# Low parts of the second-stage weights made on VectorE in place of GpSimd, and the norm weight applied while wo is rounded

## Chip, cores and metric

One core of one Trainium2 chip runs the kernel. The metric is the device time of one execution in microseconds. All times below are of the kernel before the change; times inside the execution come from one profiled execution and count from its first instruction.

## What is computed

The input `x` is 2 sequences of 2048 tokens with 512 features. The layer adds a gated recurrent mixer and then a linear layer with low-rank experts:

```
xn = layernorm(x)
i  = silu(xn @ Wi) * sigmoid(-(xn @ Wf));   a = sigmoid(xn @ Wf)
o  = scan over time of  o[t] = a[t] * o[t-1] + i[t]
g  = xn @ Wg
x1 = x + (o * rsqrt(mean(o*o) + eps) * g_norm_weight * silu(g)) @ Wo
x2 = layernorm(x1)
logits = x2 @ gate_w.T;  the two best of 8 experts, weights by softmax, times 16
out = x1 + x2 @ W.T + sum over experts of weight * ((x2 @ A.T) @ B.T)
```

`g_norm_weight` has one value per feature of `o`, which is a row of `Wo`; it can therefore be multiplied into `Wo`.

## The kernel before

**Two-part numbers.** Every product on TensorE (lines 836 to 842) is three matmuls of rounded operands: high by high, high by low, low by high. For each operand, ScalarE copies it into a rounded type (the high part) and another engine subtracts that from the original (the low part). This holds for activations in every block and once, at the start, for the weights. The weights are ten groups (lines 237 to 256), each loaded into a buffer that is free at the time: group 0 to 2 are the first chunk's f, i and g weights, then G1, G2, G3 are the projection weights of chunks 1 to 3 (1536 columns each), G_FFN0 and G_FFN1 the two halves of `wffn` = W, A and gate_w side by side (1296 columns each), G_WO is `wo` (2048 columns) and G_B is `wb` (512 columns). The buffer of G_FFN0 and of G_FFN1 is the same one (`xn`).

**Blocks and steps.** The tokens are cut into 8 blocks of 512, alternately of the one and of the other sequence. A step (`flow`, line 212) takes three blocks: `prev`, whose second half (experts, output) is done; `now`, whose projections, scan and attention output are done; `nxt`, whose first layernorm is prepared. In the first step `prev` is None. Each engine has a program of its own in a fixed order; semaphores join them.

**One step.** For each chunk c of 128 features TensorE runs the projections f, i and g (12 matmuls each). ScalarE takes sigmoids (`forget`, `put`, `output_gate`), squares and high parts. VectorE runs, per chunk, `silu_i`, `scan` (a multiply at line 605, the scan at 610), `gated` (617, 619, 624) and `og_lo` (628). Projection i of a chunk waits until `silu_i` of the chunk before has emptied its bank. Behind the four chunks VectorE transposes the squares (683), reduces them (688, `partial_sums`), and TensorE sums them over partitions (939) in the middle of the first attention output (line 949).

**The next block's layernorm.** VectorE's `norm1_stats(nxt)` makes means and variances, GpSimd takes the power -1/2 (343), VectorE's `norm1_send` transposes them (569). SyncE then runs `broadcast_stats`: four small writes into DRAM (276), a wait, and one load that spreads them over all partitions (278). GpSimd's `centre` (351) subtracts the mean in four passes, VectorE's `norm1_apply` (575) multiplies, ScalarE's `t1_hi` (411) and VectorE's `t1_lo` (584) split. TensorE's projection f of chunk 0 takes the four parts as they come. Behind that stands `residual` on VectorE (703), with the second layernorm, and then `silu_i` of the next step's chunk 0.

**Weights in the first step.** VectorE makes the low parts of groups 1, 2, G1, G2 and G3 (545). GpSimd makes those of group 0, G_FFN0, G_WO, G_FFN1 and G_B (364), and multiplies the raw `wo` by the norm weight before that, in four passes (361), so that ScalarE's rounding of `wo` (one pass of 2048 columns, line 401) waits for them.

**SyncE's queue.** All DMAs are issued by SyncE in program order. Its part ahead of the first step ends with

```
load_group(G_WO)
sp.wait_ge(s_wlo_pool, 2)
load_group(G_FFN1)
```

and the first instruction of its first step is the wait for the statistics in `broadcast_stats(nxt)`.

Of the kernel before, what the change touches and what calls it, by code (L numbers as in the profile page):

```python
# [33 lines left out]
def hgrn_lora_moe(nc, x_in, xT_in, gn_in, wproj_in, wo_in, wffn_in, wb_in, out):  # L34
# [28 lines left out]
    with ctx:  # L63
# [6 lines left out]
        def sem(name):  # L70
            return ctx.enter_context(nc.semaphore(name))
# [105 lines left out]
        s_out = [sem("out0_stored"), sem("out1_stored")]  # L177
        s_const = sem("constants_made")
        s_ident, s_quads = sem("ident_zeroed"), sem("quads_made")
        s_gnw = sem("wo_scaled")  # L180
        s_table = sem("sigmoid_table_loaded")
        s_whi, s_wlo, s_wlo_pool = sem("weights_hi"), sem("weights_lo"), sem("weights_lo_by_pool")

# [71 lines left out]
        group(4, flat(wffn_in[:, hi_half, :]), flat(wffn_h[:, hi_half, :]), flat(wffn_l[:, hi_half, :]))  # L255
        group(3, wb_in, wb_h[:, :], wb_l[:, :])

        AFTER = {G3: 2, G_WO: G3}
        s_stage = [sem(f"weights{g}_loaded") for g in range(len(GROUPS))]
        BY_POOL = (0, G_FFN0, G_WO, G_FFN1, G_B)  # L260

        block = ctx.enter_context(nc.Block())

        @block.sync
        def _(sp):
            def load_x(b):
                sp.dma_start(x[b.par][:, :, :], x_v[b.par, b.tb]).then_inc(s_x[b.par], 16)

            def load_xT(b):
                sp.dma_start(xT[:, :, :], xT_v[b.par, b.tb]).then_inc(s_xT, 16)  # L270

            def broadcast_stats(b):

                sp.wait_ge(s_stT, b.j)
                for q in range(NSQ):
                    sp.dma_start(stats_row[:, q * SQ:(q + 1) * SQ], stats1T[q * SQ:q * SQ + 2 * NT, :]).then_inc(s_row, 16)
                sp.wait_ge(s_row, NSQ * 16 * b.j)
                sp.dma_start(stats_bc[:, :, :, :].rearrange("p n s t -> p (n s t)"),
                             stats_row.rearrange("c t -> (c t)").partition_broadcast(P)).then_inc(s_bc, 16)

            def store_out(b):
                for n in range(NT):
                    sp.wait_ge(s_ob, NT * b.j + n + 1)
                    sp.dma_start(out[b.par, bass.ds(b.tb * TOK + n * P, P), :], out_tile(b, n)).then_inc(s_out[n % 2], 16)

            def load_x_tile(n):
                sp.dma_start(x[0][:, n, :], x_v[0, 0][:, n, :]).then_inc(s_xt[n], 16)

            def load_group(g):
                if g in AFTER:  # L290
                    sp.wait_ge(s_wlo, AFTER[g])
                sp.dma_start(GROUPS[g][1], GROUPS[g][0]).then_inc(s_stage[g], 16)

            load_x_tile(0)
            load_x_tile(1)
            load_group(0)
            load_x_tile(2)
            load_x_tile(3)
            for g in (1, 2, G1, G2):
                load_group(g)  # L300
            sp.dma_start(gn[:, :], gn_in).then_inc(s_gn, 16)
            load_group(G_B)
            load_group(G3)
            sp.wait_ge(s_t1, NT)
            load_group(G_FFN0)
            sp.wait_ge(s_wlo, G1)
            load_x(Block(1, 1, 0))
            sp.wait_ge(s_wlo, G2)
            load_xT(Block(1, 1, 0))
            load_group(G_WO)  # L310
            sp.wait_ge(s_wlo_pool, 2)
            load_group(G_FFN1)

            def step(prev, now, nxt):
                if prev is not None and nxt is not None:
                    sp.wait_ge(s_x1, NT * now.j)
                    load_x(nxt)
                    sp.wait_ge(s_t1lo, NK * now.j + NK)
                    load_xT(nxt)
                if nxt is not None:  # L320
                    broadcast_stats(nxt)
                if prev is not None:
                    store_out(prev)

            flow(sp, step)
            store_out(LAST)
            for i in range(2):
                sp.wait_ge(s_out[i], NBLK * NT // 2 * 16)

        @block.gpsimd  # L330
        def _(pool):
# [18 lines left out]
                    part = xT[:, k, :].rearrange("p (n t) -> p n t", t=P)  # L350
                    nc.gpsimd.tensor_tensor(part, part, stats_bc[:, :, 0, :], ALU.subtract).then_inc(s_cen, 1)  # L351

            def split_weights(g):
                _, raw, hi, lo, _ = GROUPS[g]
                if g == G_WO:

                    pool.wait_ge(s_stage[g], 16)
                    pool.wait_ge(s_gn, 16)
                    for k in range(NK):
                        part = raw[:, k * D:(k + 1) * D]  # L360
                        nc.gpsimd.tensor_scalar(part, part, gn[:, k:k + 1], 1.0, ALU.mult, ALU.mult).then_inc(s_gnw, 1)
                    pool.wait_ge(s_gnw, NK)
                pool.wait_ge(s_whi, g + 1)
                nc.gpsimd.tensor_tensor(lo, raw, hi.bitcast(F32), ALU.subtract).then_inc(s_wlo_pool, 1)

            for n in range(NT):
                pool.wait_ge(s_ve1, n + 1)
                nc.gpsimd.tensor_tensor(mv1[:, n, 1:2], ve1[:, n:n + 1], minus_half[:, 0:1],
                                        ALU.pow).then_inc(s_rstd1, 1)
                if n == 1:  # L370
                    split_weights(0)

            split_weights(G_FFN0)
            split_weights(G_WO)

            def step(prev, now, nxt):
                if nxt is not None:
                    norm1(nxt)
                if prev is None:
                    split_weights(G_FFN1)  # L380
                    split_weights(G_B)
                if nxt is not None:
                    centre(nxt)
                pool.wait_ge(s_ms, NSQ * (now.j + 1))
# [9 lines left out]
        def _(act):  # L394
            def split_weights(g):
                _, raw, hi, _, _ = GROUPS[g]
                if g == G_WO:
                    act.wait_ge(s_gnw, NK)
                else:
                    act.wait_ge(s_stage[g], 16)  # L400
                nc.scalar.activation(hi, raw, ACT.Copy).then_inc(s_whi, 1)

            def first_t1_hi(n):
                act.wait_ge(s_t1, n + 1)
# [90 lines left out]
            def step(prev, now, nxt):  # L495
# [3 lines left out]
                moves = prev is not None and not transposed_by_pe(prev)  # L499
                for c in range(NK):  # L500
                    forget(now, c)
                    if prev is None and c > 0:
                        split_weights((G_FFN0, G_WO, G_FFN1)[c - 1])
                    if moves and c < 2:
                        x2_moves(prev, c, (0, 1))
                    put(now, c)
# [1 line left out]
                        x2_moves(prev, c, (2, 3))  # L508
                    if prev is None and c == 0:
                        split_weights(G3)  # L510
                    if prev is None and c == 3:
                        split_weights(G_B)
                    output_gate(now, c)
# [16 lines left out]
                if nxt is not None:  # L530
                    for k in range(NK):
                        t1_hi(now, nxt, k)
                if prev is not None:
                    act.wait_ge(s_hw, prev.j + 1)

# [5 lines left out]
        def _(dve):  # L541
            def split_weights(g):
                _, raw, hi, lo, _ = GROUPS[g]
                dve.wait_ge(s_whi, g + 1)
                nc.vector.tensor_tensor(lo, raw, hi.bitcast(F32), ALU.subtract).then_inc(s_wlo, 1)

            def norm1_stats(b):

# [164 lines left out]
            def norm2_apply(b, n):  # L713

                by_pe = transposed_by_pe(b)
                if n == 0:
                    if is_block(b, 0):
                        dve.wait_ge(s_wlo_pool, len(BY_POOL))
                    elif is_block(b, 1):
                        dve.wait_ge(s_t2, NT)  # L720
                    else:
                        dve.wait_ge(s_x2mv, MOVES * (b.j - 1))
# [47 lines left out]
            def step(prev, now, nxt):  # L770
# [2 lines left out]
                    split_weights(G2)  # L773
                for c in range(NK):
                    silu_i(now, c)
                    if c == 2 and prev is not None and nxt is not None:
                        norm1_send(nxt)
                    scan(now, c)
                    if prev is not None and c == 3:
# [3 lines left out]
                        t2_lo(prev, 3)  # L783
                    if prev is None and c == 0:
                        split_weights(G3)
                    gated(now, c)
                    if is_block(prev, 0) and c == 0:
                        t2_lo(prev, 0)
# [1 line left out]
                    og_lo(now, c)  # L790
                    if prev is not None and not transposed_by_pe(prev) and c < 2:
                        x2_lo(prev, c)
                    if c == 1 and nxt is not None:
                        norm1_stats(nxt)
                    if c == 2 and prev is not None:
                        expert_inputs(prev)
                    if c == 2 and prev is None:
                        norm1_send(nxt)
                squares_transposed(now)
                if prev is not None:  # L800
                    partial_sums(now)
                for n in range(NT):
                    if nxt is not None:
                        norm1_apply(nxt, n)
                    if prev is None and n == 0:
                        partial_sums(now)
                    if prev is not None:
                        final(prev, n, bank_e2(n))
                    if nxt is not None and n > 0:
# [2 lines left out]
                        mean_square(now)  # L812
                if nxt is not None:
                    t1_lo(nxt, NK - 1)
                residual(now, 0)
                for n in range(1, NT):
                    residual(now, n)
# [17 lines left out]
        def _(pe):  # L835
# [49 lines left out]
            def expert_first(b, n):  # L885
# [2 lines left out]
                if n < 3:  # L888
                    pe.wait_ge(s_x1, NT * b.j + n + 2)
                if n == 0 and is_block(b, 0):  # L890
                    pe.wait_ge(s_wlo_pool, len(BY_POOL))
                terms = [(x2T_h[:, k, tok(n)], x2T_l[:, k, tok(n)], wffn_h[:, k, HALF:FW], wffn_l[:, k, HALF:FW])
                         for k in range(NK)]
                product(bank_e1(n)[:, 0:HALF], terms).then_inc(s_e1, 1)
# [54 lines left out]
            def first_attention_out(b):  # L949

                def terms(n, ks):
                    return [(ogT_h[:, k, tok(n)], ogT_l[:, k, tok(n)], wo_h[:, k, :], wo_l[:, k, :]) for k in ks]
                pe.wait_ge(s_wlo_pool, 3)
                pe.wait_ge(s_oglo, NK - 1)
                for n in range(NT):
                    product(bank_wo(n)[:, :], terms(n, range(NK - 1)), stop=False)
# [95 lines left out]
```

## Time and profile before

| | |
|---|---|
| median of 3 runs | 559.64 us |
| lowest and highest run | 558.13 and 560.25 us |
| span of the profiled execution, first to last instruction | 554.3 us |
| TensorE busy | 523.1 us, 94% |
| VectorE busy | 444.6 us, 80% |
| ScalarE busy | 245.7 us, 44% |
| GpSimd busy | 102.5 us, 18% |
| mean granted TensorE clock | 0.988 |

The profile gives the profiled execution's span; its own time on the device's clock is not recorded beside it, and the median of the runs is 5.4 us above the span. In the rows PE is TensorE, DVE VectorE, ACT ScalarE, POOL GpSimd and SPq SyncE's queue. L605 is line 605 of the kernel. A duration includes the time in which an instruction that has been started stands still inside its engine. Busy shares are averages over the span; the first block, in which weights are split and no second half of an earlier block is at work, is read by itself from the timeline.

### The profile page before, as it was taken

The page shows a single profiled execution, that of the slowest core. Times are in us where ns is not written, and L with a number is a line of the kernel's source. Part 1 is how long each engine was busy: PE and PEld are TensorE (multiplying, and loading weights), DVE is VectorE, ACT ScalarE, POOL GpSimd, SP SyncE. Part 2 cuts the span into 40 slices and gives each one's busy share as a digit, 9 for nine tenths or more (in the row PEclk, how much of TensorE's full clock was granted, in tenths as well). Part 3 has the DMA queues.
Part 4 walks back from the last instruction along what each step waited for, and adds up shares of the span by engine and source line. Part 5 has one row for each costly group of instructions (what it writes and reads, how often), then busy time and mean ns, then how long its engine had stood idle before and what let it go on. Part 6 is the DMA issues. An engine that isn't in the chain of part 4 may idle for free.

```text
span 554.3 us, 7449 instructions
## 1 busy us (share of the span) xinstructions
PE 523.1 (94%) x2598; PEld 444.0 (80%) x2598; DVE 444.6 (80%) x872; ACT 245.7 (44%) x504; POOL 102.5 (18%) x103
## 2 busy tenths in 40 slices
PE   8988799999997999989999899998999999999997
PEld 7867588898786987878879788788887888878887
DVE  7798999897489975899758997689866898577573
ACT  5643234322953239532594317923079321973020
POOL 3085520312003120031100321031200402000110
PEclk9998899999998999999999999998999999999999
DMA  7911040122101231012401024010140110000202
GB/s 265 330 51 39 0 152 2 40 76 91 61 3 38 77 111 42 1 39 76 151 0 38 0 76 151 0 38 27 50 153 0 39 45 32 2 0 2 76 2 76
DMA packets 15644, 33.96 MB, mean 61 GB/s; under 512 B 1664, under 2 KB 1664, under 8 KB 15488
## 3 DMA queue, kind: packets, MB, share of 16 engines
q1 hardware_dynamic: 15616, 33.61, 17.0%
q8 instruction: 15, 0.25, 0.2%
q14 instruction: 13, 0.11, 0.1%
HBM read 25.18 MB, written 8.42 MB: 61 GB/s over the span
## 4 chain that ended last, share of the span: by engine, by line
issue 48%; PE 29%; DVE 10%; POOL 7%; ACT 4%; DMA 1%; SPq 0%; POOLq 0%; DVEq 0%; ACTq 0%
PE psum_m L839 4%; PE psum_m L840 4%; PE psum_m L841 4%; POOL xT L351 4%; POOL rstd L388 2%; PE psum_f L839 1%; DVE o L610 1%; PE psum_i L839 1%; PE psum_i L841 1%; PE psum_f L841 1%; PE psum_i L840 1%; PE psum_f L840 1%; DVE value L605 1%; PE psum_t L839 1%; PE psum_t L840 1%
## 5 line engine op out<-in xcount | busy, mean ns | idle before, releaser
L839 PE MATMUL psum_i<-xnT_h,wproj_h 128*128 128x512 f32 x128 | 51.9, 405 | 10.9 <-DVE value L600 10.9
L839 PE MATMUL psum_m<-wffn_h,x2T_h 128*128 128x324 f32 x188 | 60.2, 320 | 0.0
L840 PE MATMUL psum_m<-wffn_l,x2T_h 128*128 128x324 f32 x188 | 59.4, 316 | 0.0
L841 PE MATMUL psum_m<-wffn_h,x2T_l 128*128 128x324 f32 x188 | 59.3, 315 | 0.0
L600 DVE TENSOR_TENSOR value<-psum_i,value 128x512 f32<-128x512 f32 x32 | 22.0, 688 | 43.3 <-ACT value L446 43.3
L839 PE MATMUL psum_f<-xnT_h,wproj_h 128*128 128x512 f32 (+1 forms) x132 | 51.5, 390 | 0.0
L840 PE MATMUL psum_i<-xnT_l,wproj_h 128*128 128x512 f32 x128 | 51.2, 400 | 0.0
L841 PE MATMUL psum_i<-xnT_h,wproj_l 128*128 128x512 f32 x128 | 51.2, 400 | 0.0
L841 PE MATMUL psum_f<-xnT_h,wproj_l 128*128 128x512 f32 (+1 forms) x132 | 51.2, 388 | 0.0
L840 PE MATMUL psum_f<-xnT_l,wproj_h 128*128 128x512 f32 (+1 forms) x132 | 51.1, 387 | 0.0
L839 PE MATMUL psum_g<-xnT_h,wproj_h 128*128 128x512 f32 x128 | 50.9, 397 | 0.0
L441 ACT ACTIVATE decay<-psum_f 128x512 f32<-128x512 f32 x32 | 18.8, 589 | 71.8 <-PE psum_f L841 71.6
L840 PE MATMUL psum_g<-xnT_l,wproj_h 128*128 128x512 f32 x128 | 50.6, 395 | 0.0
L841 PE MATMUL psum_g<-xnT_h,wproj_l 128*128 128x512 f32 x128 | 50.5, 394 | 0.0
L351 POOL TENSOR_TENSOR xT<-xT,stats_bc 128x512 f32<-128x512 f32 x28 | 37.8, 1380 | 37.6 <-DMA stats_bc<-stats_row 37.6
L610 DVE TENSOR_TENSOR_SCAN o<-decay,carry,value 128x512 f32<-128x512 f32 x32 | 42.3, 1322 | 1.1
L423 ACT ACTIVATE stats_bc<-xn 32x256 f32<-32x256 f32 x96 | 39.8, 414 | 2.2
L423 ACT ACTIVATE outb<-xn 32x256 f32<-32x256 f32 x96 | 39.8, 414 | 2.2
L839 PEld LDWEIGHTS psum_i<-xnT_h,wproj_h 128*128 128x128 f32 x128 | 24.4, 191 | 19.5 <-DVE value L600 13.9
L462 ACT ACTIVATE inject<-o 128x512 f32<-128x512 f32 x24 | 15.2, 633 | 55.3 <-DVE o L610 55.2
L839 PE MATMUL psum_m<-wo_h,ogT_h 128*128 128x512 f32 x96 | 39.0, 406 | 0.0
L840 PE MATMUL psum_m<-wo_l,ogT_h 128*128 128x512 f32 x96 | 38.4, 400 | 0.0
(174 smaller groups left out, 1294.1 us busy)
## 6 DMA issues: line engine op xcount, KB each, us to landing
x_seq<-in_x SPq DMA_DIRECT2D x7, 1024.0 KB, 5.3
xT<-in_xT SPq DMA_DIRECT2D x7, 1024.0 KB, 7.6
out<-outb SPq DMA_DIRECT2D x28, 256.0 KB, 2.0
stats_bc<-stats_row SPq DMA_DIRECT2D x7, 512.0 KB, 3.6
xn<-in_wffn SPq DMA_DIRECT2D x2, 648.0 KB, 5.0
x_seq<-in_x SPq DMA_DIRECT2D x4, 256.0 KB, 3.8
x<-in_wo SPq DMA_DIRECT2D x1, 1024.0 KB, 6.1
out<-x SPq DMA_DIRECT2D x4, 256.0 KB, 2.0
```

The lines of the kernel that those rows point to most:

```text
L351: nc.gpsimd.tensor_tensor(part, part, stats_bc[:, :, 0, :], ALU.subtract).then_inc(s_cen, 1)
L388: nc.gpsimd.tensor_tensor(rstd2[:, n:n + 1], ve2[:, n:n + 1], minus_half[:, 0:1], ALU.pow).then_inc(s_rstd2, 1)
L423: nc.scalar.activation(dst, src, ACT.Copy).then_inc(s_x2mv, 1)
L441: nc.scalar.activation(decay[:, :], bank[QF][:, :], ACT.Sigmoid).then_inc(s_decay, 1)
L462: nc.scalar.activation(dst[:, :], o[:, :], ACT.Square).then_inc(s_sq, 1)
L600: nc.vector.tensor_tensor(value[:, :], bank[QI][:, :], value[:, :], ALU.mult).then_inc(s_u, 1)
L605: nc.vector.tensor_tensor(value[:, :], value[:, :], inject[:, :], ALU.mult).then_inc(s_v, 1)
L610: nc.vector.tensor_tensor_scan(o[:, :], decay[:, :], value[:, :], state, ALU.mult, ALU.add).then_inc(s_scan, 1)
L839: nc.tensor.matmul(dst, lh, rh, start=start and t == 0, stop=False)
L840: nc.tensor.matmul(dst, lh, rl, start=False, stop=False)
L841: last = nc.tensor.matmul(dst, ll, rh, start=False, stop=stop and t == len(terms) - 1)
```

## The change

The low parts of `wo`, both halves of `wffn` and `wb` are made by VectorE; GpSimd keeps group 0. The norm weight is no longer multiplied into the raw `wo`. ScalarE rounds `wo` in four passes with the norm weight as the activation's scale, and VectorE makes the low part in four passes of raw times weight minus high part. ScalarE's and VectorE's splits stand at other places in the first step, `norm1_stats` and `norm1_send` of the first step stand one chunk later, and the waits of SyncE, VectorE and TensorE on GpSimd's counter become waits on VectorE's.

```diff
+        WLO_WO, WLO_FFN0, WLO_B, WLO_FFN1 = range(G3 + 1, G3 + 5)
+        WHI = {g: i + 1 for i, g in enumerate((0, 1, 2, G1, G2, G3, G_FFN0, G_B, G_FFN1))}
-        BY_POOL = (0, G_FFN0, G_WO, G_FFN1, G_B)
 # SyncE
             load_group(G_WO)
-            sp.wait_ge(s_wlo_pool, 2)
+            sp.wait_ge(s_wlo, WLO_FFN0)
             load_group(G_FFN1)
 # GpSimd
-            split_weights(G_FFN0)
-            split_weights(G_WO)
...
-                if prev is None:
-                    split_weights(G_FFN1)
-                    split_weights(G_B)
 # ScalarE
+            def split_scaled_wo():
+                _, raw, hi, _, _ = GROUPS[G_WO]
+                act.wait_ge(s_stage[G_WO], 16)
+                act.wait_ge(s_gn, 16)
+                for k in range(NK):
+                    cols = slice(k * D, (k + 1) * D)
+                    nc.scalar.activation(hi[:, cols], raw[:, cols], ACT.Copy, scale=gn[:, k:k + 1]).then_inc(s_wohi, 1)
...
                     forget(now, c)
-                    if prev is None and c > 0:
-                        split_weights((G_FFN0, G_WO, G_FFN1)[c - 1])
...
                     put(now, c)
...
+                    if prev is None and c == 1:
+                        split_scaled_wo()
+                    if prev is None and c == 2:
+                        split_weights(G_FFN0)
                     if prev is None and c == 3:
                         split_weights(G_B)
...
                         t1_hi(now, nxt, k)
+                if prev is None:
+                    split_weights(G_FFN1)
 # VectorE
+            def split_scaled_wo():
+                _, raw, hi, lo, _ = GROUPS[G_WO]
+                for k in range(NK):
+                    cols = slice(k * D, (k + 1) * D)
+                    dve.wait_ge(s_wohi, k + 1)
+                    last = nc.vector.scalar_tensor_tensor(lo[:, cols], raw[:, cols], gn[:, k:k + 1],
+                                                          hi[:, cols].bitcast(F32), ALU.mult, ALU.subtract)
+                last.then_inc(s_wlo, 1)
...
-                    if c == 2 and prev is not None and nxt is not None:
+                    if c == (3 if prev is None else 2) and nxt is not None:
                         norm1_send(nxt)
                     scan(now, c)
...
                     if prev is None and c == 0:
                         split_weights(G3)
+                    if prev is None and c == 1:
+                        split_scaled_wo()
                     gated(now, c)
...
-                    if c == 1 and nxt is not None:
+                    if c == (2 if prev is None else 1) and nxt is not None:
                         norm1_stats(nxt)
...
-                    if c == 2 and prev is None:
-                        norm1_send(nxt)
                 squares_transposed(now)
-                if prev is not None:
-                    partial_sums(now)
+                partial_sums(now)
+                if prev is None:
+                    split_weights(G_FFN0)
+                    split_weights(G_B)
                 for n in range(NT):
                     if nxt is not None:
                         norm1_apply(nxt, n)
-                    if prev is None and n == 0:
-                        partial_sums(now)
...
                     t1_lo(nxt, NK - 1)
+                if prev is None:
+                    split_weights(G_FFN1)
                 residual(now, 0)
 # TensorE
-                pe.wait_ge(s_wlo_pool, 3)
+                pe.wait_ge(s_wlo, WLO_WO)
```

The waits for the last weights in `norm2_apply` and `expert_first` of block 0 become `wait_ge(s_wlo, WLO_FFN1)`.

## Rows read from the trace of the kernel before

**Rows 1.** The page, busy time of each engine, share of span, instructions.
```profile
PE 523.1 (94%) x2598; PEld 444.0 (80%) x2598; DVE 444.6 (80%) x872; ACT 245.7 (44%) x504; POOL 102.5 (18%) x103
```

**Rows 2.** TensorE's waits: total us, times, longest.
```profile
PE psum_i L839 <- DVE value L600: 10.9, 7, 3.2
...
PE psum_t L939 <- DVE osq_part L688: 3.9, 1, 3.9
```

**Rows 3.** Stretches: length, busy us and counts by engine, granted clock, DMA.
```profile
43.20:47.60 4.40, 4.40 (x12) 3.50 (x13) 4.20 (x7) 1.45 (x3) 0.44 (x1) 0.61 0.00 0
62.90:67.50 4.60, 4.60 (x14) 3.68 (x15) 4.38 (x11) 1.94 (x4) 1.52 (x1) 0.63 0.00 0
67.50:79.50 12.00, 12.00 (x56) 9.71 (x56) 10.78 (x24) 2.28 (x4) 2.91 (x4) 1.00 0.25 72
```

**Rows 4.** Timeline of VectorE, 38 to 61 us: start, duration, instruction, idle before.
```profile
38.45 3.81 DVE L561 TENSOR_SCALAR ve<-stats 128x3 f32<-128x3 f32 x1
...
43.17 0.69 DVE L605 TENSOR_TENSOR value<-value,inject 128x512 f32<-128x512 f32 x1
43.90 1.28 DVE L610 TENSOR_TENSOR_SCAN o<-decay,carry,value 128x512 f32<-128x512 f32 x1
...
50.19 0.69 DVE L600 TENSOR_TENSOR value<-psum_i,value 128x512 f32<-128x512 f32 x1 [1.99 <-ACT value L446]
50.92 2.38 DVE L605 TENSOR_TENSOR value<-value,inject 128x512 f32<-128x512 f32 x1
53.33 2.19 DVE L610 TENSOR_TENSOR_SCAN o<-decay,carry,value 128x512 f32<-128x512 f32 x1
...
57.10 1.78 DVE L624 TENSOR_TENSOR osum<-osum,inject 128x512 f32<-128x512 f32 x1
...
60.47 0.70 DVE L683 STREAM_TRANSPOSE inject<-osum 128x512 f32<-128x512 f32 x1
```

**Rows 5.** Timeline of GpSimd, 37 to 62 us.
```profile
37.68 4.56 POOL L364 TENSOR_TENSOR wo_l<-x,wo_h 128x2048 fp32r<-128x2048 f32 x1 [2.67 <-ACT wo_h L401]
...
54.41 7.27 POOL L351 TENSOR_TENSOR xT<-xT,stats_bc 128x512 f32<-128x512 f32 x4
```

**Rows 6.** Groups by line and shape: count, busy us, mean ns, idle before.
```profile
L584 DVE TENSOR_TENSOR xnT_l<-xT,xnT_h 128x512 fp32r<-128x512 f32 x28 | 18.6, 682 | 0.1
...
L401 ACT ACTIVATE wffn_h<-xn 128x1296 fp32r<-128x1296 f32 x2 | 2.6, 1290 | 0.0
...
L545 DVE TENSOR_TENSOR wproj_l<-xT,wproj_h 128x1536 fp32r<-128x1536 f32 x1 | 1.8, 1752 | 0.0
```

**Rows 7.** Timeline of GpSimd in block 1, 100 to 108 us.
```profile
101.66 5.10 POOL L351 TENSOR_TENSOR xT<-xT,stats_bc 128x512 f32<-128x512 f32 x4 [6.14 <-DMA stats_bc<-stats_row]
```

**Rows 8.** VectorE's waits: total us, times, longest.
```profile
DVE stats1T L569 <- POOL stats L343: 3.1, 6, 0.5
```

**Rows 9.** Timeline of SyncE's queue, 22 to 60 us: start and duration of issues.
```profile
30.05 0.34 SPq L292 DMA_DIRECT2D xn<-in_wffn  x1
48.23 1.34 SPq L276 DMA_DIRECT2D stats_row<-stats1T  x4
50.51 0.35 SPq L278 DMA_DIRECT2D stats_bc<-stats_row  x1
```

**Rows 10.** DMA issues at 30, 50 and 5 us: KB, us to landing.
```profile
xn<-in_wffn SPq DMA_DIRECT2D x1, 648.0 KB, 3.9
...
stats_bc<-stats_row SPq DMA_DIRECT2D x1, 512.0 KB, 3.8
...
gn<-in_gn SPq DMA_DIRECT2D x1, 2.0 KB, 7.6
```

**Rows 11.** Timelines of VectorE and TensorE, 67 to 80 us.
```profile
68.01 0.75 DVE L703 SCALAR_TENSOR_TENSOR x<-psum_m,rr,x_seq 128x512 f32<-128x512 f32 x1
...
77.84 0.68 DVE L600 TENSOR_TENSOR value<-psum_i,value 128x512 f32<-128x512 f32 x1
...
79.53 0.48 PE L839 MATMUL psum_i<-xnT_h,wproj_h 128*128 128x512 f32 x1
```

More of the change, by code:

```diff
@@ L179, in hgrn_lora_moe @@
         s_ident, s_quads = sem("ident_zeroed"), sem("quads_made")
-        s_gnw = sem("wo_scaled")
+        s_wohi = sem("wo_scaled_hi")
         s_table = sem("sigmoid_table_loaded")
@@ L351, in centre, with split_first_weights @@
                     nc.gpsimd.tensor_tensor(part, part, stats_bc[:, :, 0, :], ALU.subtract).then_inc(s_cen, 1)
[L353 to L363, printed above, removed]
+            def split_first_weights():
+                _, raw, hi, lo, _ = GROUPS[0]
+                pool.wait_ge(s_whi, 1)
                 nc.gpsimd.tensor_tensor(lo, raw, hi.bitcast(F32), ALU.subtract).then_inc(s_wlo_pool, 1)
@@ L370, in _ @@
                 if n == 1:
-                    split_weights(0)
-            split_weights(G_FFN0)
-            split_weights(G_WO)
+                    split_first_weights()
             def step(prev, now, nxt):
@@ L396, in split_weights @@
                 _, raw, hi, _, _ = GROUPS[g]
[L397 to L400, printed above, removed]
+                act.wait_ge(s_stage[g], 16)
                 nc.scalar.activation(hi, raw, ACT.Copy).then_inc(s_whi, 1)
+            def split_scaled_wo():
[5 more added lines that the diff above has]
+                    nc.scalar.activation(hi[:, cols], raw[:, cols], ACT.Copy, scale=gn[:, k:k + 1]).then_inc(s_wohi, 1)
             def first_t1_hi(n):
@@ L543, in split_weights @@
                 _, raw, hi, lo, _ = GROUPS[g]
-                dve.wait_ge(s_whi, g + 1)
+                dve.wait_ge(s_whi, WHI[g])
                 nc.vector.tensor_tensor(lo, raw, hi.bitcast(F32), ALU.subtract).then_inc(s_wlo, 1)
+            def split_scaled_wo():
[6 more added lines that the diff above has]
+                last.then_inc(s_wlo, 1)
             def norm1_stats(b):
@@ L717, in norm2_apply @@
                     if is_block(b, 0):
-                        dve.wait_ge(s_wlo_pool, len(BY_POOL))
+                        dve.wait_ge(s_wlo, WLO_FFN1)
                     elif is_block(b, 1):
@@ L890, in expert_first @@
                 if n == 0 and is_block(b, 0):
-                    pe.wait_ge(s_wlo_pool, len(BY_POOL))
+                    pe.wait_ge(s_wlo, WLO_FFN1)
                 terms = [(x2T_h[:, k, tok(n)], x2T_l[:, k, tok(n)], wffn_h[:, k, HALF:FW], wffn_l[:, k, HALF:FW])
```

## The prediction

> **What bounds the kernel now.** I read the busy line first, then TensorE's waits, then the stretches of the first block, then what stands behind each wait. TensorE is busy 94% of the span [rows 1], so time can be had only where it waits or runs slowly. Its list of waits [rows 2] puts the two longest single ones, 3.2 and 3.9 us, into the first block (block 0, 14.6 to 67.5 us): one on silu_i of chunk 2, one on the partial sums. After each the granted clock of the next stretch is 0.61 and 0.63, near the 1.2 GHz level, where the stretch after them has 1.00 [rows 3]. Twelve matmuls take 4.4 us in such a stretch; at 1.00, 48 projection matmuls and 8 transposes take 12.0 us, so about 2.8 us for twelve: each dip costs 1.6 us. The first block thus loses 3.2 + 3.9 + 2 x 1.6 = 10.3 us on TensorE.
>
> Both waits are VectorE's lateness, and that lateness comes from GpSimd. VectorE's instructions with two SBUF inputs, and one small tensor_scalar, are stretched while a GpSimd tensor_tensor runs: the 3-element add at 38.45 takes 3.81 us and ends as GpSimd's subtraction for wo (37.68 + 4.56) ends [rows 4, 5]. The multiply of chunk 3 takes 2.38 us and its scan 2.19; in chunk 2, undisturbed, they take 0.69 and 1.28. The osum add of chunk 3 takes 1.78, by the same shape 0.69 undisturbed, and the og subtraction behind it is stretched the same way. One more multiply of 2.38 us stands in chunk 1, and the rows show only the one.
>
> **What is removed.** GpSimd's four large subtractions and the four scalings go. By the rows above VectorE gets back 3.6 on the small add (a 3-element instruction, some 0.2 by itself), 2 x 1.69 = 3.4 on the multiplies, 0.9 on the scan, 1.1 on the osum add and as much on the subtraction behind it: together 10.1 us by the end of chunk 3. (Stalls of 0.3 and less are left out.) The last two of these overlap the centring of the next block, which stays, but which the change starts later (below), behind chunk 3.
>
> **What VectorE gets.** Each price comes from a row [rows 6]. wo: four scalar_tensor_tensor of 128x512; the trace has that instruction only with a PSUM input, 0.75 us [rows 11]. Floor: a plain subtraction, 0.68; ceiling: a GpSimd pass of the same size, 1.27 [rows 7]. I take 0.70, 2.8 us for four; the ceiling adds 2.3. The two halves of wffn: 1296 columns at 1.75 us for 1536 make 1.5 us each. wb: 0.7. On ScalarE the wo pass becomes four instructions with a scale, each about a third of a 1296-column pass of 1.29 us plus its start, some 0.55; they wait for the load of wo, which came before GpSimd could use it. They are hidden, since VectorE's own four run one behind the other just after them; without that cover they would cost their 2 us.
>
> The Trainium skill speaks against this choice: "Vector Engine (DVE) Microarchitecture Reference", section "Points that are easy to get wrong", says that scalar_tensor_tensor with two non-bf16 SBUF sources runs at half throughput. No row has that form with two SBUF sources. By that rule the four would take about 1.3 us each, an estimate, and the forecast below would be some 2.4 us longer.
>
> **VectorE to the end of chunk 3.** Before, the transpose of the squares starts at 60.47 [rows 4]. Take away 10.1; 0.9 for chunk 1, whose sigmoid no longer stands behind the wffn pass on ScalarE (between 0 and the pass, 1.29); and 1.0 of the 1.99 us idle ahead of chunk 3, which norm1_stats, moved there, fills (the other 1.0 comes back ahead of chunk 2, where nothing covers ScalarE's sigmoid any longer; ends 0 and 2). Add 2.8 for wo, and 0.45 because norm1_send now stands right behind the stats and waits for GpSimd's power (3.1 us in six such waits, [rows 8]). That is 60.47 - 10.1 - 0.9 - 1.0 + 2.8 + 0.45 = 51.7. silu_i of chunk 2 and the partial sums are then in time for TensorE, which would leave block 0 at 67.5 - 10.3 = 57.2. That is where the gain is.
>
> **What is late next: SyncE's queue.** The load of the second wffn half is issued in the SP program ahead of the first broadcast_stats, and it now waits for VectorE's wffn subtraction, where it waited for GpSimd's and went at 30.05, long before the statistics [rows 9]. VectorE does that subtraction only behind the partial sums: 51.7 + 0.6 + 0.6 (transpose and reduction; 0.70 the transpose in [rows 4], each started 0.1 before the one ahead ends) + 1.5 = 54.4. Behind the waiting load stand the four row writes of the statistics, though they are ready at about 46.9 (chunk 3 took 60.47 - 50.19 = 10.3, without its stalls of 4.8 it is 5.5 long, and they are ready 0.7 behind its start), then the wait for them, and the broadcast. GpSimd's centring waits for the broadcast, VectorE's norm1_apply for the centring, TensorE's block 1 for that. The four writes are moved past 648 KB in one queue. That load alone takes 3.9 us to land, and a 2 KB load issued behind larger ones took 7.6 us, where a 512 KB one into an empty queue takes 3.8 [rows 10]. So I let the writes land behind the wffn load: 54.4 + 3.9 + 0.2 = 58.5; the broadcast lands 3.8 later, at 62.3. Before, it was issued at 50.51 and centring began at 54.41 [rows 5, 9].
>
> **From the broadcast to block 1.** Centring is four GpSimd passes of 1.27 us [rows 7], and VectorE's two-input work on SBUF takes turns with it: in block 0 the four took 7.27 us against 5.10 undisturbed [rows 5, 7]. From the landing: two passes 2.5, then apply 0.65, pass 3 1.27, apply 0.65, pass 4 1.27, then free of GpSimd t1_lo, apply, t1_lo, mean_square, apply at 0.6 to 0.7 each [rows 6]: 9.1. ScalarE then makes t1_hi of the last part (0.7) and only then the high part of the second wffn half (1.29), and VectorE its low part (1.45), which the program puts ahead of residual: 9.1 + 0.7 + 1.29 + 1.45 = 12.5 us. Without any turns it would be 10.1. Residual starts at 62.3 + 12.5 = 74.8 in place of 68.01 [rows 11], 6.8 us later.
>
> TensorE has the last part of xnT at about 62.3 + 10.4 = 72.7, then needs 0.7 for the rest of projection f, 3 x 2.8 for i, g and f of chunk 1, 0.8 for transposes and 1.6 for a cold clock: 84.2. VectorE's silu_i of chunk 0 follows residual by 77.84 - 68.01 = 9.83 and takes 0.68: 74.8 + 9.83 + 0.7 = 85.3. It is the later one, and projection i of chunk 1, at 79.53 before [rows 11], starts at 85.3. From there to the end both engines are shifted alike, and the chain is as before. Sum: +5.8 us. The profiled execution's span is 554.3; the median of the runs, 559.64, lies 5.4 above it, and I add the difference to both: 560.1 for the span, 565.4 for the run.
>
> **The rivals.** (1) The first block's gain goes through. For: everything that [rows 2] shows in block 0 disappears. Against: the SP queue. It needs the broadcast to leave in time. A start of residual at 69.0, which leaves i of chunk 1 where it is (its slack is 1.0), means a landing at 56.5 and VectorE's wffn subtraction done by 48.6, 5.8 earlier than I sum; earlier than that the kernel is faster. If the statistics left as they are made (46.9) they would land some 6 later, near 53, the centring would lie under chunk 3, residual would start near 63.0 and i of chunk 1 some 5.5 earlier than before: 554. (2) The row writes pass the large load, and centring costs no turns. For: they are 4 KB in small pieces. Against: [rows 10]. The broadcast then goes 2.3 after the first write, as in [rows 9]: 54.8 + 2.3 + 3.8 = 60.9, residual 71.0, i of chunk 1 at 81.5: +2.0, 561.6. (3) TensorE, warm again after its long wait, idles 2.6 us ahead of i of chunk 1 and loses the clock once more, as in [rows 3]: +1.6, 567. Against: after both waits in block 0 the low clock came at once, and here it would be spent before that idle.
>
> **How the numbers follow.** Forecast 0.52, rival 1 0.12, rival 2 0.18, rival 3 0.13; 0.05 for scalar_tensor_tensor at its ceiling, 567.7. The unknown terms (0.9, 1.0, the wo passes, landing) leave +-2 around 565.4: 563 to 567.5. To hold 8 in 10 the range takes in most of rivals 2 and 3: 560 to 568.5. No change is within 0.5% (2.8 us), about what a measurement of this kernel can tell: 556.8 to 562.4. Faster 0.12 (rival 1), same 0.18 (rival 2), slower 0.70.
>
> **What would show it.** VectorE's stalls of chunks 1 to 3 gone, TensorE through attention out without a wait and near 57; on SP the second wffn load at about 54.4 and the row writes right behind it, where they were at 48.23; GpSimd's first centring near 62 with an idle time ended by the broadcast; one wait of TensorE of some 10 us ahead of block 1, and residual near 75. A broadcast before 53 makes the prediction wrong in sign; one near 58 to 61 in size.

## The result and the profile after

The changed kernel takes 566.63 us (566.18 to 567.52, 4 runs) against 559.54 (558.13 to 560.25, 4 runs): ratio 1.0138, 95% interval 1.0108 to 1.0168, 7.1 us slower. Its profiled execution has a span of 565.7 and took 567.5, the slowest of its four. The profile of before has a span of 554.3; by the same 1.8 us around the span it belongs to an execution of about 556.1, faster than each of its timed runs. So profiles are compared here event by event in blocks 0 and 1, times by medians and ratios. Line numbers shift with each edit: L607 here is L600 before.

TensorE's waits, changed kernel (as [rows 2]):

```profile
PE psum_f L848 <- DVE xnT_l L591: 12.0, 2, 11.8
PE psum_i L848 <- DVE value L607: 11.5, 8, 2.0
```

The waits of 3.2 and 3.9 us in block 0 are gone, and one of 11.8 us stands ahead of block 1, on the low part of the normalised input. Stretches (as [rows 3]):

```profile
14.60:56.90 42.30, 42.30 (x184) 33.83 (x182) 34.84 (x53) 19.73 (x32) 1.02 (x1) 1.00 0.34 124
56.90:68.80 11.90, 0.12 (x1) 0.00 (x0) 5.19 (x4) 1.26 (x2) 5.83 (x4) 0.60 0.14 49
68.80:73.85 5.05, 4.83 (x12) 3.36 (x13) 4.35 (x10) 2.44 (x3) 1.51 (x1) 0.60 0.00 0
73.85:82.25 8.40, 8.40 (x37) 6.70 (x36) 7.82 (x17) 2.28 (x4) 2.16 (x3) 1.00 0.00 1
85.20:89.50 4.30, 4.26 (x13) 3.36 (x14) 4.18 (x7) 2.23 (x5) 0.00 (x0) 0.66 0.97 368
```

TensorE works through block 0 without a gap at full clock and is done at 56.9, 10.6 us earlier than before. It then stands for 11.9 us, where VectorE is busy for 5.2 and GpSimd for 5.8 of them: nobody works through the whole of it. Who is it waiting for? SyncE's queue (as [rows 9]) and GpSimd:

```profile
53.80 0.34 SPq L293 DMA_DIRECT2D xn<-in_wffn  x1
54.18 1.37 SPq L277 DMA_DIRECT2D stats_row<-stats1T  x4
58.42 0.35 SPq L279 DMA_DIRECT2D stats_bc<-stats_row  x1
```

```profile
62.31 5.83 POOL L352 TENSOR_TENSOR xT<-xT,stats_bc 128x512 f32<-128x512 f32 x4 [16.35 <-DMA stats_bc<-stats_row]
```

The statistics were transposed at 46.00, and their row writes leave 8.2 us later, right behind the wffn load. From the writes to the broadcast it takes 4.24 us, 2.28 in [rows 9]. GpSimd idles 16.35 us for the broadcast. VectorE (as [rows 4, 11]):

```profile
29.50 2.73 DVE L550 SCALAR_TENSOR_TENSOR wo_l<-x,gn,wo_h 128x512 fp32r<-128x512 f32 x4
...
46.00 0.21 DVE L576 STREAM_TRANSPOSE stats1T<-stats 128x32 f32<-128x32 f32 x1 [0.53 <-POOL stats L344]
...
50.93 0.70 DVE L690 STREAM_TRANSPOSE inject<-osum 128x512 f32<-128x512 f32 x1
...
52.27 1.50 DVE L542 TENSOR_TENSOR wffn_l<-xn,wffn_h 128x1296 fp32r<-128x1296 f32 x1
...
63.61 3.41 DVE L582 TENSOR_TENSOR xT<-xT,stats_bc 128x512 f32<-128x512 f32 x2 [9.24 <-POOL xT L352]
...
73.13 1.51 DVE L542 TENSOR_TENSOR wffn_l<-xn,wffn_h 128x1296 fp32r<-128x1296 f32 x1 [0.48 <-ACT wffn_h L385]
74.67 0.75 DVE L710 SCALAR_TENSOR_TENSOR x<-psum_m,rr,x_seq 128x512 f32<-128x512 f32 x1
```

The four wo passes take 2.73 us, and the squares are transposed 9.5 us earlier than before. Then 9.24 us of idle, the first two norm1_apply stretched to 3.41 by turns with GpSimd, the second wffn half just ahead of residual, and residual 6.7 us late. TensorE's projection i of chunk 1 follows that:

```profile
85.24 0.51 PE L848 MATMUL psum_i<-xnT_h,wproj_h 128*128 128x512 f32 x1 [1.96 <-DVE value L607]
```

### The profile page after: what moved, and what is told of

It is laid out like the page before. It is cut to its first block, busy times and chain, and to the rows that moved or that the text cites. A ratio compares the mean times of both kernels' runs of the same rounds, so it can differ in the third digit from the quotient of the medians.

```text
span 565.7 us, 7450 instructions
## 1 busy us (share of the span) xinstructions
PE 525.2 (93%) x2598; PEld 444.9 (79%) x2598; DVE 443.0 (78%) x879; ACT 246.7 (44%) x507; POOL 84.2 (15%) x95
## 4 chain that ended last, share of the span: by engine, by line
issue 54%; PE 24%; DVE 8%; POOL 8%; ACT 3%; DMA 2%; SPq 0%; POOLq 0%; DVEq 0%; ACTq 0%
PE psum_m L848 4%; PE psum_m L850 4%; PE psum_m L849 4%; POOL xT L352 4%; POOL rstd L375 2%; PE psum_i L848 1%; PE psum_t L848 1%; PE psum_i L850 1%; PE psum_t L850 1%; PE psum_t L849 1%; POOL rr L372 1%; PE psum_i L849 1%; ACT stats_bc L416 1%; DVE x L710 1%; DVE bn L713 1%
## 5 line engine op out<-in xcount | busy, mean ns | idle before, releaser
L607 DVE TENSOR_TENSOR value<-psum_i,value 128x512 f32<-128x512 f32 x32 | 22.0, 689 | 47.1 <-ACT value L439 40.4
L352 POOL TENSOR_TENSOR xT<-xT,stats_bc 128x512 f32<-128x512 f32 x28 | 36.3, 1328 | 53.5 <-DMA stats_bc<-stats_row 53.5
L404 ACT ACTIVATE xnT_h<-xT 128x512 fp32r<-128x512 f32 x28 | 17.7, 632 | 58.3 <-DVE xT L582 58.3
L617 DVE TENSOR_TENSOR_SCAN o<-decay,carry,value 128x512 f32<-128x512 f32 x32 | 41.1, 1284 | 1.1
L848 PEld LDWEIGHTS psum_f<-xnT_h,wproj_h 128*128 128x128 f32 x132 | 25.0, 190 | 19.4 <-issue 12.5
```

The source lines that it names most:

```text
L404: nc.scalar.activation(xnT_h[:, k, :], xT[:, k, :], ACT.Copy).then_inc(s_t1hi, 1)
L607: nc.vector.tensor_tensor(value[:, :], bank[QI][:, :], value[:, :], ALU.mult).then_inc(s_u, 1)
L617: nc.vector.tensor_tensor_scan(o[:, :], decay[:, :], value[:, :], state, ALU.mult, ALU.add).then_inc(s_scan, 1)
L848: nc.tensor.matmul(dst, lh, rh, start=start and t == 0, stop=False)
```

## Experiments

Ratios are against the kernel before on the same chip. Its median was 555.81 us beside the first four runs below, 559.44 beside the next four and 557.16 beside the last two, so times measured on different chips are compared by ratio. An expectation in microseconds is to be read against the 559.54 of the result: 564.2, for instance, is a ratio of 1.0083.

**Statistics first.** SyncE loads the second wffn half behind the broadcast:

```diff
-            sp.wait_ge(s_wlo, WLO_FFN0)
-            load_group(G_FFN1)
...
                     broadcast_stats(nxt)
+                if prev is None:
+                    sp.wait_ge(s_wlo, WLO_FFN0)
+                    load_group(G_FFN1)
```

> The changed kernel with one edit: SyncE issues the load of the second wffn half behind the first broadcast of statistics, with its wait. Theory A (the wait and the load that stand ahead of the statistics in SyncE's queue cost the gain of block 0): row writes at about 46.2, broadcast at 48.5, centring from 52.3; in the changed kernel 54.18, 58.42 and 62.31. The centring then shares its time with the wffn and wb subtractions, residual starts near 67 (74.7 in the changed kernel, 68.0 in the one before), projection i of chunk 1 of block 1 near 78 (85.2). Time 558 to 560. Rival B (VectorE's added work, not the queue, holds block 1): centring earlier, but residual still after 72 and the time 564 or more.

Measured: 554.85 us, ratio 0.9985 (0.9955 to 1.0014). SyncE, GpSimd, VectorE and TensorE:

```profile
46.35 1.35 SPq L277 DMA_DIRECT2D stats_row<-stats1T  x4
48.58 0.35 SPq L279 DMA_DIRECT2D stats_bc<-stats_row  x1
53.91 0.36 SPq L293 DMA_DIRECT2D xn<-in_wffn  x1
```

```profile
52.38 7.69 POOL L353 TENSOR_TENSOR xT<-xT,stats_bc 128x512 f32<-128x512 f32 x4 [6.31 <-DMA stats_bc<-stats_row]
...
53.80 1.78 DVE L543 TENSOR_TENSOR wb_l<-outb,wb_h 128x512 fp32r<-128x512 f32 x1
55.50 3.45 DVE L583 TENSOR_TENSOR xT<-xT,stats_bc 128x512 f32<-128x512 f32 x2
...
66.60 0.75 DVE L711 SCALAR_TENSOR_TENSOR x<-psum_m,rr,x_seq 128x512 f32<-128x512 f32 x1
...
77.17 0.50 PE L849 MATMUL psum_i<-xnT_h,wproj_h 128*128 128x512 f32 x1 [1.50 <-DVE value L608]
```

Each step came within 0.9 us of where theory A put it, and no instruction of a compute engine was changed: the queue costs 8.1 us at projection i, and the ratio falls by 1.5%, some 8.5 us. A gain over the kernel before is not shown, since the interval holds 1, though TensorE is done with block 0 by 57. The four centring passes now take 7.69 us in turns with VectorE's splits, 5.83 in the changed kernel. The first norm1_apply stands behind the splits of the first wffn half and of wb and starts 3.1 us after the start of GpSimd's first pass, 1.3 in the changed kernel. Residual is only 1.4 us earlier than before the change, projection i 2.4.

**Wait and transfer apart.** The wait of SyncE stays where it is; only the load goes behind the broadcast.

```diff
             sp.wait_ge(s_wlo, WLO_FFN0)
-            load_group(G_FFN1)
...
                     broadcast_stats(nxt)
+                if prev is None:
+                    load_group(G_FFN1)
```

> The changed kernel with the wait of SyncE for VectorE's wffn subtraction kept ahead of the statistics, but the load itself issued behind the broadcast. It parts the wait from the transfer. Theory A: row writes at 53.8, the broadcast 2.3 behind them at 56.1 in place of 58.4, centring from 59.9; everything to projection i of chunk 1 is 2.4 us earlier; 564.2. If the row writes do not stand behind the large load (rival 2 of the prediction), the broadcast stays near 58 and the time at 566.6.

Measured: 560.8 us, ratio 1.0101 (1.0060 to 1.0141).

```profile
54.18 1.34 SPq L277 DMA_DIRECT2D stats_row<-stats1T  x4
56.41 0.35 SPq L279 DMA_DIRECT2D stats_bc<-stats_row  x1
```

```profile
83.44 0.50 PE L849 MATMUL psum_i<-xnT_h,wproj_h 128*128 128x512 f32 x1 [1.73 <-DVE value L608]
```

From the writes to the broadcast it is 2.23 us again in place of 4.24: the writes did stand behind the load, and rival 2 of the prediction falls. "DMA: Bandwidth & Descriptors" of the Trainium skill, section "Queues, rings and completion order", has the descriptors on each DMA engine consumed in ring order; these two rows agree. Projection i is at 83.44, 1.8 us earlier than in the changed kernel. Of the 8.1 us the transfer is about 2, the wait about 6.

**The second wffn half into the idle time.**

```diff
 # ScalarE
+                if prev is None:
+                    split_weights(G_FFN1)
                 if nxt is not None:
                     for k in range(NK):
                         t1_hi(now, nxt, k)
-                if prev is None:
-                    split_weights(G_FFN1)
 # VectorE
                     split_weights(G_B)
+                    split_weights(G_FFN1)
...
-                if prev is None:
-                    split_weights(G_FFN1)
                 residual(now, 0)
```

> The changed kernel with the second wffn half split on ScalarE ahead of t1_hi and on VectorE behind wb, ahead of norm1_apply: into the time in which both engines wait for the centring (VectorE idle from 54.3 to 63.6). Theory A counts 1.29 + 1.45 us of this split between the last t1_hi and residual, less the 0.8 in which t1_lo runs beside: residual 2.0 us earlier, at 72.7; projection i of chunk 1 then follows TensorE's transposes with hardly a wait, and the clock does not fall behind it: 2.0 + 1.4 = 3.4 us less, 563.2. If the dip of the clock has nothing to do with the wait ahead of it: 564.6. If the split was hidden: 566.6.

Measured: 561.62 us, ratio 1.0106 (1.0037 to 1.0175).

```profile
61.57 5.83 POOL L352 TENSOR_TENSOR xT<-xT,stats_bc 128x512 f32<-128x512 f32 x4 [15.80 <-DMA stats_bc<-stats_row]
...
71.93 0.75 DVE L710 SCALAR_TENSOR_TENSOR x<-psum_m,rr,x_seq 128x512 f32<-128x512 f32 x1
...
83.21 0.48 PE L847 MATMUL psum_i<-xnT_h,wproj_h 128*128 128x512 f32 x1
```

From the landing to residual it takes 10.4 us in place of 12.4, and projection i, with no wait ahead of it, is 2.0 us earlier: the term of the sum is shown. By ratios the kernel is 0.32% below the changed kernel, 1.8 us. The clock behind projection i is 1.00 here (82.5 to 90), but the interval is too wide to tell 2.0 us from 3.4, so what the clock gives in time is not settled by this run.

**Matmuls into TensorE's idle time ahead of projection i.**

```diff
                 if is_block(prev, 0):
+                    for _ in range(6):
+                        nc.tensor.matmul(main[2][:, 0:P], ident[:, :], ident[:, :], start=True, stop=True)
                 projection(now, 1, QI)
```

> The changed kernel with six extra matmuls (128x128 of the identity, into a free bank, result unused) in TensorE's idle time of 2.0 us ahead of projection i of chunk 1 of block 1. Nothing starts earlier. If the low clock behind it (12 matmuls in 4.2 us in place of 2.8) comes from this idle time, rival 3 of the prediction: 1.4 us less, 565.2, granted clock 1.00 in the stretch. If it comes from something else (the load of the chip, or the idle time of 12 us before block 1): 566.6 and the same clock.

Measured: 563.3 us, ratio 1.0126 (1.0080 to 1.0172). In its profile a wait of 0.55 us is left and the clock of projection i is 1.00:

```profile
86.40:89.20 2.80, 2.76 (x12) 2.17 (x12) 2.71 (x4) 0.73 (x2) 0.00 (x0) 1.00 1.02 380
```

The interval doesn't part the time from the changed kernel's. So it was run again, beside the changed kernel.

> The kernel with six extra matmuls in TensorE's idle time ahead of projection i of chunk 1 of block 1, beside the changed kernel on one chip. If that idle time costs the clock in every run: 1.4 us below the changed kernel. If only in some runs: less than that on the median, and the profiled run of the changed kernel may show 1.00 there. If the extra matmuls only heat the chip: no gain.

> The changed kernel itself beside the others on one chip, for the differences to it. Ratio to the kernel before 1.0138 on the first chip; the same within 0.3% expected here.

Measured: fill 564.9, ratio 1.0108 (1.0069 to 1.0146); changed kernel 567.49, ratio 1.0139 (1.0056 to 1.0222). The intervals overlap, so a gain is not shown. The profile of this second run of the changed kernel, idle time and projection i:

```profile
83.90:86.00 2.10, 1.06 (x9) 0.79 (x7) 1.66 (x4) 0.00 (x0) 0.78 (x1) 1.00 0.64 243
86.10:89.10 3.00, 2.97 (x13) 2.31 (x14) 2.88 (x5) 0.94 (x2) 0.00 (x0) 1.00 1.05 401
```

Here the wait is 1.2 us, where it was 2.0, and the clock stays at 1.00, where it fell to 0.66 in the first. So the changed kernel does not pay for this dip in every execution. Near 2 us the length of a wait does not settle it either: later in this second profile TensorE waits 2.05 us (until 249.10) and 2.19 us (until 387.89) at the same line of two steps, and the granted clock of the 4.3 us behind is 0.60 the first time and 1.00 the second.

**One part alone.** The kernel before with the wo part and the later norm; GpSimd keeps both wffn halves and wb. Beside `split_scaled_wo` on ScalarE and VectorE as in the change:

```diff
-            split_weights(G_FFN0)
-            split_weights(G_WO)
+            split_weights(G_FFN0)
...
-        BY_POOL = (0, G_FFN0, G_WO, G_FFN1, G_B)
+        BY_POOL = (0, G_FFN0, G_FFN1, G_B)
```

> The kernel before with one part of the change alone: the norm weight inside the rounding of wo, wo's low part on VectorE, and norm1_stats and norm1_send one chunk later; GpSimd keeps both wffn halves and wb. SyncE's load then waits for GpSimd's first wffn half at about 30, ahead of the statistics. Theory A: the wo part is the part that gives; the wait of 3.2 us on silu_i of chunk 2 goes, TensorE still waits some 3 us on the partial sums (GpSimd's second wffn half and wb stretch chunk 3), centring from about 54, residual near 63.5, projection i of chunk 1 of block 1 near 74: 5 us faster than before, ratio 0.990. Rival: GpSimd's other passes stretch VectorE as much as before and only 1 us is left, ratio 0.998.

Measured: 557.27 us, ratio 0.9962 (0.9922 to 1.0003). The rival is the nearer: theory A's 0.990 lies outside the interval, and projection i is at 79.81, not at 74. VectorE in chunk 3, and TensorE's wait:

```profile
48.88 3.31 DVE L614 TENSOR_TENSOR value<-value,inject 128x512 f32<-128x512 f32 x1
52.23 2.20 DVE L619 TENSOR_TENSOR_SCAN o<-decay,carry,value 128x512 f32<-128x512 f32 x1
...
56.74 1.75 DVE L633 TENSOR_TENSOR osum<-osum,inject 128x512 f32<-128x512 f32 x1
58.42 1.75 DVE L637 TENSOR_TENSOR ogT_l<-gate,ogT_h 128x512 fp32r<-128x512 f32 x1
```

```profile
PE psum_t L948 <- DVE osq_part L697: 7.0, 1, 7.0
```

The wait on chunk 2 has moved into the one on the partial sums, 7.0 us in place of 3.9: GpSimd's remaining passes and the centring stretch these four instructions by 5.7 us. The wo part alone does not bring the gain of block 0; other parts of the change were not run alone.

**Laid out again.** All splits are made by the same engines as in the change, and SyncE sends the statistics first. ScalarE rounds the first wffn half at chunk 1 and the second ahead of t1_hi. On VectorE the norm is at its old chunks, the first wffn half behind chunk 2, and wb in block 1:

```diff
-                    if c == (3 if prev is None else 2) and nxt is not None:
+                    if c == 2 and nxt is not None:
                         norm1_send(nxt)
...
-                    if c == (2 if prev is None else 1) and nxt is not None:
+                    if prev is None and c == 2:
+                        split_weights(G_FFN0)
+                    if is_block(prev, 0) and c == 1:
+                        split_weights(G_B)
+                    if c == 1 and nxt is not None:
                         norm1_stats(nxt)
...
-                if prev is None:
-                    split_weights(G_FFN0)
-                    split_weights(G_B)
                 for n in range(NT):
```

> The changed kernel with VectorE's order of block 0 laid out again: norm1_stats and norm1_send at the chunks where they stood before the change, SyncE's wffn load behind the statistics, the first wffn half split at chunk 1 (ScalarE) and behind chunk 2 (VectorE), the wb subtraction in block 1. Theory A (block 1 starts when VectorE has gone through the centring and the splits behind it): row writes near 39, centring from about 45 under chunk 3, VectorE through the partial sums near 55, residual near 62, projection i of chunk 1 of block 1 near 72.5, against 79.5 before the change: 6 to 7 us faster than the kernel before, ratio 0.988. Rival B (turns with GpSimd give back under chunk 3 what the earlier centring saves): residual near 66 as with the statistics first alone, ratio 0.996 to 1.0.

> The laid-out version again, beside its successor on one chip. Ratio to the kernel before 0.9891 on the last chip; 0.987 to 0.992 expected.

Measured: 553.02 us, ratio 0.9891 (0.9818 to 0.9965); on the other chip 550.96, ratio 0.9889 (0.9849 to 0.9929). It beats the kernel before by 1.1% and, beside it on one chip, the changed kernel by 2.5%. Projection i of the first run:

```profile
74.93 0.50 PE L849 MATMUL psum_i<-xnT_h,wproj_h 128*128 128x512 f32 x1 [1.73 <-DVE value L607]
```

It is at 74.93 and 73.17 in the two runs, residual at 64.36 and 62.61. The ratio is theory A's (0.988) and not rival B's; the events of the first run are 2.4 us later than theory A has them. What each of the moves gives by itself was not measured. One step further, wo one chunk later on ScalarE and on VectorE; VectorE's part:

```diff
-                    if prev is None and c == 1:
+                    if prev is None and c == 2:
                         split_scaled_wo()
```

> The laid-out version (norm back at its chunks, statistics first on SyncE, splits spread) with one more step: wo is rounded and split one chunk later, in chunk 2, so that neither ScalarE nor VectorE stands still for its load (VectorE idle 1.57 us ahead of it there) and the statistics leave some 4 us earlier. Theory A (VectorE's order in block 0 sets when block 1 starts): row writes near 37.5, partial sums near 54.6 in place of 56.9, TensorE's waits of 0.4 and 1.3 us in block 0 gone, projection i of chunk 1 of block 1 near 72.6 in place of 74.9: ratio 0.985. Rival: the centring, now also under chunk 2, takes the gain back in turns with VectorE: ratio 0.989 as before this step.

Measured: 553.2 us, ratio 0.9901 (0.9867 to 0.9934), the same as without. The statistics did leave at 37.20, but VectorE pays in turns with the earlier centring:

```profile
43.93 1.61 DVE L636 TENSOR_TENSOR ogT_l<-gate,ogT_h 128x512 fp32r<-128x512 f32 x1
45.46 2.59 DVE L543 TENSOR_TENSOR wffn_l<-xn,wffn_h 128x1296 fp32r<-128x1296 f32 x1
```

The subtraction for wffn takes 2.59 us in place of 1.50, the rival's way.

## Why the prediction was right

The forecast was 565.4; measured 566.63. Step by step, forecast and profile after: transpose of the squares 51.7 and 50.93; wffn subtraction done and load issued 54.4 and 53.80; broadcast issued 58.5 and 58.42; centring from 62.3 and 62.31; residual 74.8 and 74.67; projection i 85.3 and 85.24. Two small errors cancelled, which is luck: VectorE's block 0 was 0.8 us shorter than summed, and the broadcast left 0.7 us behind the landing of the large load, not 0.2. The span of the profiled execution was 565.7 and not the 560.1 of the forecast: of the 5.4 us that were added between span and run, only 1.8 lie around the span, and the rest came from a profile of before that is of a fast execution. The forecast of the run is its median plus the shift and does not suffer from it.

- The gain of block 0 was sized right: 10.3 us summed, TensorE done 10.6 us earlier.
- The wo passes cost 0.68 us each, at the floor of their bounds. The Trainium skill, "Vector Engine (DVE) Microarchitecture Reference", section "Points that are easy to get wrong", has this form at half throughput; the measurement doesn't show that, since a plain subtraction of the same size takes 0.69.
- The turns of VectorE and GpSimd were needed: without them the sum gave 10.1 us from landing to residual, with them 12.5; measured 12.4. Within it, the terms up to the last norm1_apply add up to 9.3, not to the 9.1 that was written; measured 8.95.
- What was off is the clock, and the path from projection i to the end. TensorE arrived at 83.3 rather than 84.2, because the low clock behind the long wait was over by 73, inside projection f, and most of it hid there. The idle time was 2.0 us, and in the profiled execution the clock fell behind it (0.66, projection i 4.23 us in place of 2.8): rival 3, on top of the forecast. The prediction's reason against rival 3, that the low clock would be spent before that idle, did not hold: it was spent, and the clock fell again.
- The shift of projection i is 5.7 us (5.8 in the sum); the measured 7.1 has some 1.4 us more, which the sum put at nothing with "the chain is as before". A dip of 1.4 would fill it, but the second profile of the same kernel has no dip there and its runs the same ratio, so that it is this one stretch is not shown. From projection i to the end the profile before takes 474.8 us and the two of the changed kernel 480.5 and 479.5. The second wffn half into the idle time and the two fills, in which TensorE also waits some 12 us ahead of block 1, take 477.6 to 479.2; the others 474.3 to 475.9, but for one part alone with 477.9. So there may be a cost behind projection i that goes with the change; what makes it stays open, and the low-clock stretches below are a part of it.
- Rival 1 was priced wrongly: with the statistics on time it put 554 on a base of 559.6, and the run gave 0.9985, about 559. It counted 10 us from the landing to residual, with the centring under chunk 3, which by the prediction's own sum was over at 51.7, ahead of that landing. The run took 14.2: the turns of both engines, which it left out, and 1.8 us because two of VectorE's splits then stand between the landing and norm1_apply.

The page's clock line, one digit for each fortieth of the span, before and after, shows dips (digits under 9). The first two of before and the first of after lie in and behind block 0, the second of after is the one behind the idle time of 2.0 us; two more follow in the line of before, three in that of after, in blocks where the two programs are alike:

```profile
PEclk9998899999998999999999999998999999999999
```

```profile
PEclk9999598999999999989999999998999989999999
```

## What to carry to other kernels

When work moves to another engine, follow every semaphore that it raises into the DMA queue: a queue is a program in order, and a wait that was always met becomes a wait for all that stands behind it. The repair is a move of two lines, but look then at what comes next, since the gain of the first stage is kept only if the stage behind it has its inputs earlier too. Where one engine takes turns with several passes of another, moving one of them can leave the stall standing one instruction further on: here it went from the wait on chunk 2 to the one on the partial sums.

## What the runs showed of the hardware

- Four small writes issued 0.4 us behind a load of 648 KB in the same queue: the load that waits for them is issued 2.0 us later (4.24 us behind the first write against 2.23; 3.87 to 4.31 in the five profiles with that order).
- VectorE's instructions with two SBUF inputs and GpSimd's passes stretch each other: a 128x512 subtraction takes 1.75 us in place of 0.69 beside the centring, and the four centring passes take 5.83 to 7.71 us in place of 5.10.
- TensorE's granted clock fell behind some waits of about 2 us and not behind others: 0.66 over the 4.3 us behind 1.96 us, and, in the second profile of the same kernel, 0.60 behind 2.05 us and 1.00 behind 2.19 us. Behind waits of 1.2 to 1.7 us at projection i it was 1.00 (six profiles). Behind the idle time of 11.8 us it was 0.60 over the next 5.05 us, near the 1.2 GHz level.
